# One unit of h and mixed x per tile, compact mixing weights and an eight-bit rescale on VectorE, in an adaLN + MX feed-forward kernel

## The diff under test

- A tile's unit is now `h` of the tile (1376 columns) and mixed x of the tile four ahead (512 columns), 1888 columns wide; the bunches on the side and unit x1 are gone, and all four units of w_down stand ahead of all tiles.
- Ten mixes are done ahead of the tiles and one after the gate and up products of each of tiles 0 to 21. The weights of the mix are kept as `aggT`, 32 columns wide; a mix is four 32 x 32 matmuls at four positions in the array in place of one 128 x 128 matmul.
- ScalarE no longer converts eight bits to bf16. VectorE multiplies the eight-bit values by a float32 scale (one per group) and writes bf16; GpSimd does that for the 512 columns of mixed x, and scales up all 1888 columns.
- The ring of x has 3 bunches instead of 7, the staging ring 4 buffers instead of 3, the ring of transposed units 6 instead of 3.

```diff
 UNITS = ([("w", 0), ("w", 1), ("w", 2), ("w", 3), ("x", 0), ("w", 4), ("w", 5), ("d", 0), ("d", 1), ("d", 2),
-          ("t", 0), ("x", 1), ("t", 1), ("d", 3)] + [("t", t) for t in range(2, TILES)])
+          ("d", 3)] + [("t", t) for t in range(TILES)])
...
+def with_c(p):
+    return is_tile(p) and UNITS[p][1] + AHEAD < TILES
...
 def pool_parts(p):
-    g = width(p) // GROUP
-    if p == LASTP:
-        return []
-    if is_tile(p + 1):
-        return [(0, 16), (16, g)] if g > 43 else [(0, g)]
-    return [(0, g // 2)]
+    first, last = span(p)
+    if with_c(p):
+        return [(0, XG), (XG, last)]
+    if not is_tile(p) or p == LASTP:
+        return [(first, (first + last) // 2)]
+    return [(first, last)]
...
-MIXES = {0: 4, 1: 4, 2: 4, 3: 3, 4: 3, 5: 2}
-def mixes_before(j):
-    return EARLY + sum(MIXES.get(i, 0) for i in range(j))
+def c_before(t):
+    return min(EARLY + t, TILES)
...
-        def scaled_down(eng, v, by):
-            g = by.shape[1]
-            return eng.tensor_tensor(pairs(v), pairs(v), by.unsqueeze(2).broadcast_to([P, g, GROUP // 2, 2]), ALU.mult)
+        def scaled_down(eng, p, g0, g1):
+            return eng.tensor_tensor(groups(q16[:, p % 3, g0 * GROUP:g1 * GROUP]),
+                                     groups(q8[:, p % 2, g0 * GROUP:g1 * GROUP]),
+                                     wide(sc[:, p % 3, g0:g1]), ALU.mult)
...
+            def scale_down_c(p):                      # GpSimd
+                pool.wait_ge(sc_r, p + 1)
+                pool.wait_ge(cast_r, p + 1)
+                pool.wait_ge(turn_r[p % 3], turn_count(p - 3))
+                scaled_down(pool, p, 0, XG).then_inc(downc_r, 1)
+            for p in range(LASTP + 1):
+                if p > 0 and with_c(p - 1):
+                    scale_down_c(p - 1)
+                pool.wait_ge(inv_r, p + 1)
...
+                for g0, g1 in pool_parts(p):
+                    scaled_up(pool, p, g0, g1).then_inc(up_pool, 1)
...
-            def convert(p):                           # ScalarE
-                w = width(p)
-                act.wait_ge(round_r, p + 1)
-                if p >= 3:
-                    act.wait_ge(turn_r[p % 3], turn_count(p - 3))
-                act.activation(q16[:, p % 3, 0:w], q8[:, p % 2, 0:w], ACT.Copy).then_inc(conv_r, 1)
...
+            for t in range(TILES):                    # ScalarE
+                p = FIRST + t
+                for s in range(3):
+                    silu(t, s)
+                for i in range(c_before(t), c_before(t + 1)):
+                    evict_mixed(i)
+                scales(p)
...
+            for t in range(TILES):                    # VectorE
+                p = FIRST + t
+                if t >= 4:
+                    add_x(t - 4)
+                gate(t, 0)
+                if with_c(p):
+                    maxima(p, 0, XG)
+                gate(t, 1)
+                gate(t, 2)
+                maxima(p, XG, span(p)[1])
+                scale_up(p - 1)
+                cast(p - 1)
+                scale_down(p - 1)
...
             def mix(i):                               # TensorE
...
-                pe.matmul(mixed(i)[:, :], bd[:, i, :], x_tile(i),
-                          start=True, stop=True).then_inc(mix_r, 1)
+                for bl in range(BT):
+                    rows = slice(C * bl, C * bl + C)
+                    last = pe.matmul(mixed(i)[rows, :], aggT[rows, i, :], X[rows, i // BUNCH % XRING, i % BUNCH, :],
+                                     start=True, stop=True, tile_position=(C * bl, C * bl))
+                last.then_inc(mix_r, 1)
```

More of the change, by code:

```diff
@@ L14 @@
 FC = (F + P - 1) // P
+QC = DC + FC
 ROWS = FC
@@ L18, with span, vector_part, max_count @@
 WG = WIDE // GROUP
+XG = D // GROUP
+QMAX = 240.0
 SLICES = [512, 512, 352]
 OFF = [0, 512, 1024]
-QMAX = 240.0
 BUNCH = 4
 BUNCHES = TILES // BUNCH
-XRING = 7
-EARLY = 12
-HALF = 0, WG // 2
+XRING = 3
+CRING = 8
+AHEAD = 4
+EARLY = 10
+STAGES = 4
+QRING = 6
 UNITS = ([("w", 0), ("w", 1), ("w", 2), ("w", 3), ("x", 0), ("w", 4), ("w", 5), ("d", 0), ("d", 1), ("d", 2),
-          ("t", 0), ("x", 1), ("t", 1), ("d", 3)] + [("t", t) for t in range(2, TILES)])
+          ("d", 3)] + [("t", t) for t in range(TILES)])
 AT = {unit: p for p, unit in enumerate(UNITS)}
+FIRST = AT["t", 0]
 LASTP = len(UNITS) - 1
 def is_tile(p):
-    return 0 <= p <= LASTP and UNITS[p][0] == "t"
-def width(p):
+    return UNITS[p][0] == "t"
+def with_c(p):
+    return is_tile(p) and UNITS[p][1] + AHEAD < TILES
+def span(p):
     kind, n = UNITS[p]
     if kind == "w":
-        return 2 * D if n == 0 else 4 * D
-    return WIDE if kind == "x" else F
+        return 0, (2 if n == 0 else 4) * XG
+    if kind == "x":
+        return 0, WG
+    return 0 if with_c(p) else XG, XG + F // GROUP
 def pool_parts(p):
-    g = width(p) // GROUP
-    if p == LASTP:
-        return []
-    if is_tile(p + 1):
-        return [(0, 16), (16, g)] if g > 43 else [(0, g)]
-    return [(0, g // 2)]
-def pool_groups(p):
-    return pool_parts(p)[-1][1] if pool_parts(p) else 0
+    first, last = span(p)
[4 more added lines that the diff above has]
+    return [(first, last)]
 def pool_count(p):
     return sum(len(pool_parts(i)) for i in range(p + 1))
+def vector_part(p):
+    return pool_parts(p)[-1][1], span(p)[1]
 def vector_count(p):
-    return sum(pool_groups(i) < width(i) // GROUP for i in range(p + 1))
+    return sum(vector_part(i)[0] < vector_part(i)[1] for i in range(p + 1))
+def max_count(p):
+    return sum(2 if with_c(i) else 1 for i in range(p + 1))
+def tiles_with_c(p):
+    return sum(with_c(i) for i in range(p + 1))
 def turns(p):
@@ L125, in adaln_mx_ffn @@
         X = sb("X", [P, XRING, BUNCH, D], f32)
-        stage = sb("stage", [P, 3, WIDE], f32)
+        CX = sb("CX", [P, CRING, D], f32)
+        stage = sb("stage", [P, STAGES, WIDE], f32)
         wT = sb("wT", [P, 2 * DC, ROWS * P], bf16)
         wdT = sb("wdT", [P, FC, D], bf16)
-        XT = sb("XT", [P, 2, BUNCH * DC, P], bf16)
-        QT = sb("QT", [P, 3, FC, P], bf16)
-        S = sb("S", [P, 3, F], f32)
+        XT = sb("XT", [P, BUNCH * DC, P], bf16)
+        QT = sb("QT", [P, QRING, QC, P], bf16)
+        S = sb("S", [P, 3, D + F], f32)
         yo = sb("yo", [P, 4, D], f32)
@@ L136, in adaln_mx_ffn @@
         ex = sb("ex", [P, 2, WG], i16)
-        sc = sb("sc", [P, 3, WG, 2], bf16)
         inv = sb("inv", [P, 2, WG], f32)
+        sc = sb("sc", [P, 3, WG], f32)
         q8 = sb("q8", [P, 2, WIDE], f8)
         q16 = sb("q16", [P, 3, WIDE], bf16)
[L142 to L147, removed]
         ex_bias = sb("ex_bias", [P, 1], f32)
@@ L189, in mixed @@
         def mixed(i):
-            if i < EARLY:
-                return MIXED[i % 4]
-            return Y if i < mixes_before(3) and i % 2 else CP
+            return MIXED[i % 4] if i < EARLY else CP
         def summed(t):
-            return CP if t >= 5 and t % 2 else Y
+            return CP if t >= TILES - 4 and t % 2 else Y
         cond_in, cw_in, cb_in = sem("cond_in"), sem("cw_in"), sem("cb_in")
         mlp_in = [sem(f"mlp_in{n}") for n in range(3)]
-        stage_in = [sem(f"stage_in{n}") for n in range(3)]
+        w_in = [sem(f"w_in{n}") for n in range(6)]
+        d_in = [sem(f"d_in{n}") for n in range(DC)]
         x_in = [sem(f"x_in{n}") for n in range(BUNCHES)]
@@ L219, in adaln_mx_ffn, with values, scaled @@
         block = ctx.enter_context(nc.Block())
[L221 to L227, removed]
-            kind, n = UNITS[p]
+        def values(p, g0, g1):
+            kind, n = UNITS[p]
+            if kind == "t":
+                if g1 <= XG:
+                    return CX[:, (n + AHEAD) % CRING, g0 * GROUP:g1 * GROUP]
+                return S[:, n % 3, g0 * GROUP:g1 * GROUP]
+            return scaled(p, g0, g1)
+        def scaled(p, g0, g1):
+            kind, n = UNITS[p]
+            a, b = g0 * GROUP, g1 * GROUP
+            if kind == "t":
+                return S[:, n % 3, a:b]
             if kind == "x":
[L230 to L233, removed]
+                return CX[:, 0:BUNCH, :].rearrange("p t d -> p (t d)")[:, a:b]
+            if kind == "d":
+                return S[:, n, a:b] if n < 3 else stage[:, 2, a:b]
+            return stage[:, n % STAGES, a:b]
         def groups(ap):
             return ap.rearrange("p (g j) -> p g j", j=GROUP)
-        def pairs(ap):
-            return ap.rearrange("p (g j k) -> p g j k", j=GROUP // 2, k=2)
         def upper(ap):
@@ L264, in load_rows @@
                     if n == 0:
-                        sp.dma_start(rows[:, 0, m, :], w[0:P, :]).then_inc(stage_in[i], 16)
+                        sp.dma_start(rows[:, 0, m, :], w[0:P, :]).then_inc(w_in[n], 16)
                     elif n < 5:
@@ L268, in load_rows @@
                         sp.dma_start(rows[:, :, m, :],
-                                     w[r * P:(r + 2) * P, :].rearrange("(r p) d -> p r d", p=P)).then_inc(stage_in[i], 16)
```

(157 more changed lines are left out.)

202 lines of the change are left out of this document (42 added, 160 removed).

## What the kernel has to compute

```python
h   = gelu(gelu(embedding @ W0 + b0) @ W1 + b1)
att = softmax(h @ W2 + b2)                              # 128 x 8
agg_w = einsum('bk,koi->boi', att, weight)              # a 32 x 32 mixing matrix for each of 128 samples
c   = einsum('boi,bih->boh', agg_w, x) + (att @ bias_k)[:, :, None]   # "mixed x", 128 x 32 x 512

def mx_qdq(v):      # groups of 32 along the last axis
    scale = 2 ** (floor(log2(max|v| of the group)) - 7)
    q = (v / scale rounded to 4 exponent and 3 mantissa bits, clipped)
    return q * scale

g = mx_qdq(c) @ mx_qdq(w_gate).T                        # 512 -> 1376
u = mx_qdq(c) @ mx_qdq(w_up).T
out = x + mx_qdq(silu(g) * u) @ mx_qdq(w_down).T        # 1376 -> 512
```

## The kernel as it stood

| | |
|---|---|
| median of three runs | 348.98 us |
| profiled execution, its own time | 347.02 us |
| its span in the profile | 345.0 us |
| TensorE (PE) busy | 276.8 us, 80% |
| VectorE (DVE) busy | 271.7 us, 79% |
| ScalarE (ACT) busy | 193.9 us, 56% |
| GpSimd (POOL) busy | 141.9 us, 41% |
| mean granted TensorE clock | 0.951 |
| chain that ended last | PE 29%, DVE 28%, ACT 16%, issue 15%, DMA 4%, POOL 3% |

### Profiler output for the unedited kernel

One profiled execution on the slowest core, in us unless ns is written; L12 is line 12 of the kernel. 1 busy time (PEld: TensorE's weight loads), 2 busy tenths in 40 slices (PEclk: granted clock), 3 DMA queues, 4 the chain that ended last, 5 costly groups with the idle time before them and its releaser, 6 DMA issues.

```text
span 345.0 us, 3733 instructions
## 1 busy us (share of the span) xinstructions
PE 276.8 (80%) x1196; PEld 130.3 (38%) x1218; DVE 271.7 (79%) x306; ACT 193.9 (56%) x354; POOL 141.9 (41%) x79
## 2 busy tenths in 40 slices
PE   2357064467858989999999899989989999999946
PEld 1242021123413434454444344434434544444412
DVE  2668997768887637797999799789979979998871
ACT  2555989458666564656445655654564664465440
POOL 6420324122743325444564454555445424523400
PEclk9999558599989999999999999999999999999998
DMA  7789999996645125446653363485247356545534
GB/s 229 235 289 178 222 210 280 281 239 194 190 114 163 42 80 127 115 82 164 162 148 98 112 160 103 148 139 158 92 128 181 103 165 163 144 105 164 141 94 144
DMA packets 97868, 54.25 MB, mean 157 GB/s; under 512 B 81784, under 2 KB 82298, under 8 KB 97850
## 3 DMA queue, kind: packets, MB, share of 16 engines
q1 hardware_dynamic: 93044, 45.43, 53.6%
q10 hardware_dynamic: 4806, 8.59, 7.5%
HBM read 25.57 MB, written 8.39 MB: 98 GB/s over the span
## 4 chain that ended last, share of the span: by engine, by line
PE 29%; DVE 28%; ACT 16%; issue 15%; DMA 4%; POOL 3%; SPq 2%; POOLq 1%; ACTq 1%; DVEq 0%
DVE am L613 8%; PE G L786 7%; PE U L786 7%; DVE S L658 6%; ACT q L456 6%; PE Y L801 5%; DVE q L253 4%; PE CP L758 4%; PE CP L801 3%; ACT xq L462 3%; PE G L758 3%; ACT S L491 2%; DVE q L629 2%; DVE xq L253 2%; DVE xq L648 2%
## 5 line engine op out<-in xcount | busy, mean ns | idle before, releaser
L786 PE MATMUL U<-wT,XT 128*128 128x512 bf16 x383 | 136.0, 360 | 9.2 <-DMA XT<-q 8.7
L786 PE MATMUL G<-wT,XT 128*128 128x512 bf16 (+1 forms) x374 | 133.2, 360 | 9.8 <-DVE S L658 6.6
L249 POOL TENSOR_TENSOR S<-S,inv 128x1376 f32<-128x1376 f32 (+1 forms) x31 | 80.5, 2596 | 94.9 <-DVE q L253 88.5
L658 DVE TENSOR_TENSOR S<-S,U 128x512 f32<-128x512 f32 (+1 forms) x96 | 58.1, 627 | 23.0 <-ACT S L491 22.2
L456 ACT ACTIVATE q<-q 128x1376 bf16<-128x1376 fp8e4 (+2 forms) x44 | 62.6, 1422 | 9.3 <-DVE q L629 6.9
L427 ACT ACTIVATE ex<-am,ex_bias 128x43 int16<-128x43 int16 (+2 forms) x44 | 14.7, 334 | 87.9 <-DVE am L613 87.9
L786 PEld LDWEIGHTS G<-wT,XT 128*128 128x128 bf16 x384 | 37.8, 98 | 64.5 <-issue 12.5
L491 ACT ACTIVATE S<-G 128x512 f32<-128x512 f32 (+1 forms) x96 | 49.3, 542 | 15.0 <-PE U L786 15.0
L253 DVE TENSOR_TENSOR q<-q,sc 128x1376 bf16<-128x1376 bf16 (+2 forms) x44 | 41.0, 932 | 15.0 <-ACT q L456 14.9
L786 PEld LDWEIGHTS U<-wT,XT 128*128 128x128 bf16 x384 | 37.8, 98 | 39.0 <-issue 2.5
L613 DVE TENSOR_REDUCE am<-S 128x43 f32<-128x1376 f32 x32 | 50.7, 1586 | 1.1
(11 more groups left out here) (79 smaller groups left out, 216.0 us busy)
## 6 DMA issues: line engine op xcount, KB each, us to landing
X<-in_x_dram ACTq DMA_DIRECT2D x8, 1024.0 KB, 7.1
yo<-in_x_dram SPq DMA_DIRECT2D x32, 256.0 KB, 2.7
out_dram<-yo SPq DMA_DIRECT2D x32, 256.0 KB, 2.0
stage<-in_L_ffn_w_down_dram SPq DMA_DIRECT2D x4, 688.0 KB, 5.2
stage<-in_L_ffn_w_gate_dram SPq DMA_DIRECT2D x4, 512.0 KB, 5.3
stage<-in_L_ffn_w_up_dram SPq DMA_DIRECT2D x4, 512.0 KB, 7.2
stage<-in_L_ffn_w_gate_dram SPq DMA_DIRECT2D x2, 256.0 KB, 2.8
stage<-in_L_ffn_w_up_dram SPq DMA_DIRECT2D x2, 256.0 KB, 4.2
```

What stands on the lines that cost most here:

```text
L249: return eng.tensor_tensor(groups(v), groups(v), by.unsqueeze(2).broadcast_to([P, g, GROUP]), ALU.mult)
L658: dve.tensor_tensor(hidden(t, s), hidden(t, s), U[s][:, 0:SLICES[s]], ALU.mult).then_inc(mul_r, 1)
L786: last = pe.matmul(bank[:, 0:w], xk, wT[:, m * DC + k, OFF[s]:OFF[s] + w], start=(k == 0), stop=(k == DC - 1))
```

## Timing with the edit

Change in run time: +3.2%.

The changed kernel took 354.94 us (median of four runs, 354.21 to 355.33); the kernel before took 346.75 us beside it (343.40 to 350.35). The ratio is 1.032, 95% interval 1.028 to 1.036: slower. The profiled execution took 354.21 us, its span is 352.2 us.

What follows compares the result with a forecast made beforehand. TensorE was taken as the floor, 7.02 us a tile before the added mix. From the profiled 347 us, plus 6, minus 13 and plus 9 gave 349, with a little for partial matmul overlap 353 us; 8 times in 10 between 337 and 384.

Steps and rivals of the forecast that it cites:

- "slower" the likeliest verdict: Whole kernel: chance 0.44 of slower by over 2%, 0.34 within 2%, 0.22 faster by over 2%.
- the head: Ahead of the tiles: the rescale of eleven weight and x units makes it about 6 us longer.
- the middle: Tiles 4 to 21: rise from 7.63 to 8.1 us a tile, plus 9 us.
- the end: The last ten tiles: stay near 7.6 us each.
- the 4 us kept for a partial overlap of the small matmuls: Mixes on TensorE: up to 1.2 us more in each of 18 tiles; a little included, raising 349 to 353 us.
- forecast 1591 ns for 1376 columns: VectorE's rescale with a one-per-group float32 factor: priced like the float32 multiply, 1591 ns against 883 ns in bf16.
- GpSimd's presence: VectorE in the tiles: 7 to 7.7 us a tile, most when GpSimd works beside it.
- Tiles 0 to 4: Lose mixes that wait on ScalarE, unit x1 and unit d3: 46 us become about 33, minus 13.
- The mean of 7.63 us: Kernel before: time a tile from the reduces of tiles 4 and 31, 206 us apart; baseline for tiles 4 to 21.
- the feared tail of 385 us: Mixes on TensorE: small matmuls run one after another, 3 us or more a mix; 18 tiles at 10 us, 385 us.
- The way to the other side: Not slower: TensorE at 7.9 and VectorE at 7.0 us; last ten tiles gain 0.6 us each, about 340 us.
- the 7 to 7.7 that the prediction had estimated: VectorE's time a tile in us, with the short maxima and the wider rounding.

## Afterwards

### Why the prediction was right in its total and wrong in its parts

The main cause of the slowdown is that the change lets GpSimd's scale-up start beside VectorE's rounding and rescale, and one of the two engines then waits for the whole instruction of the other: a rounding of 2048 columns took 2.76 us beside a scale-up of GpSimd and 1.23 us alone. One wait that makes GpSimd start after VectorE's rescale of the unit before, ahead of the tiles and in tile 0, took the changed kernel from 354.94 to 338.43 us, 2.1% faster than the kernel before (95% interval 1.2 to 3.0%) instead of 3.2% slower; with the same wait in the last three tiles too it took 335.21 us.

The prediction was 353 us with "slower" the likeliest verdict, and the kernel took 354.94. That the total came out is luck: against the profiled run the head was 7.4 us longer than its term, the middle 9.7 us shorter, the end 7.3 us longer, and the 4 us kept for a partial overlap of the small matmuls were not needed.

- **The head, forecast 6 us longer, was 13.4 us longer.** This step failed. It counted only the slower rescale of the eleven weight and x units, and left out that VectorE's rounding and rescale wait for GpSimd. With GpSimd made to wait instead, and the rescale as slow as ever, the head was 76.0 us long, against 75.6 in the kernel before: the waiting was 13.0 us, nearly all of the loss. The term that the sum did have came out too small and was then hidden. The rescale was sized rightly as an instruction (forecast 1591 ns for 1376 columns, measured 1.59 us), but units of 2048 columns take 2.29 us instead of 1.22, and the lone durations of the eleven units add up to 9.8 us more, not 6; leaving the slow rescale out of them (bf16 in its place) brought 11.3 us. The head could carry this work, and that of one more unit of w_down, because VectorE's idle time went: in the first 76 us VectorE was busy 54.9 us in the kernel before and 66.1 in the changed kernel with the wait. The prediction had GpSimd's presence lengthen VectorE's work in the tiles, where from tile 1 to tile 28 it did not, and left it out of the head, where it did.
- **Tiles 0 to 4, forecast 13 us shorter, were 12.8 us shorter.** Unit x1, unit d3 and the mixes that waited on ScalarE had stood there. Which of the three gave how much was not tested. The head took the whole of this gain back.
- **The middle, forecast 9 us longer, was 0.7 us shorter.** The period was sized rightly (8.1 forecast, 8.12 measured from tile 7 on), and its cause too, one mix a tile on a full TensorE: with the tile mixes cut to 32 of 512 columns the tiles took 7.26 us. The step that failed is the baseline. The mean of 7.63 us from tile 4 to 31 was applied to tiles 4 to 21, but the kernel before took 145.0 us for the 18 tiles from 4 to 22, 8.05 us each, the step from tile 4 to tile 5 alone 12.8, with the last mixes near it; its last nine took 6.80 each, less than TensorE's 7.02, since VectorE made up a lag there. The changed kernel's 144.2 us are 8.01 a tile, the same pace.
- **The last tiles, forecast unchanged, were 6.0 us longer from tile 22 to tile 31 and 1.3 after it**, in part for the same baseline (6.80 us before, VectorE's 7.24 after), in part because three rescales took 3.88, 3.88 and 2.70 us behind GpSimd instead of 1.59. Making GpSimd wait there brought 3.2 us. VectorE's 7.24 us a tile lie within the 7 to 7.7 that the prediction had estimated.
- **The small matmuls, the feared tail of 385 us, did not show.** In the tiles four of 32 x 32, in two passes each, took 1.06 us together, the large one 1.02. The Trainium skill (TensorE: Matmul & The Clock Gate, Part 3: Packing small matmuls — row/col tiling) says that tiles in different row groups run at the same time; the trace agrees for float32, with eight records in the time of two.
- **The way to the other side was named with the wrong lever.** The prediction's case for a faster kernel asked for shorter tiles (7.0 us on VectorE, 340 us in all). The kernel gets to 335.21 us with the middle tiles as they are, by making GpSimd wait ahead of them and in the last three.

Why the kernel before had little of this loss is read from its code and trace and was not tested by putting anything back into it. Its GpSimd holds a wait that the change left out. An excerpt:

```python
def ended(p):                       # kernel before, GpSimd, ahead of the scale-up of unit p
    if is_tile(p):
        pool.wait_ge(round_r, p)
    elif p >= 2:
        pool.wait_ge(down_r, p - 1)
```

A round of VectorE there is the maxima of a unit, scale-up and rounding of the unit before it, and the rescale of the one before that. From the third unit on, GpSimd could scale up the unit only when VectorE had ended that rescale, so not beside the rounding and rescale of the round. The second unit has no such wait, and in the units ahead of the tiles the rounding that stands beside it is the only one drawn out, 2.28 us for 1024 columns instead of the 0.69 that it took in the changed kernel with the wait (GpSimd, then VectorE):

```profile
14.69 2.07 POOL L249 TENSOR_TENSOR stage<-stage,inv 128x1024 f32<-128x1024 f32 x1 [1.92 <-ACT inv L430]
```

```profile
15.03 2.28 DVE L629 TENSOR_SCALAR q<-stage 128x1024 fp8e4<-128x1024 f32 x1
```

Its roundings of 2048 columns took 1.23 us throughout, and three scale-ups of VectorE 1.45 to 1.83 us instead of 1.22. Between 30 and 55 us the wait was not even the last: ScalarE, busy for 36.6 us of the 50 between 20 and 70 us with conversions and copies (13.6 in the changed kernel), gave out its factors later. In the changed kernel the middle tiles are safe for a like reason: GpSimd first rescales the 512 columns of mixed x, and that waits for VectorE's rounding. The weight and x units, tile 0 and tiles 29 to 31 have no such work before their scale-up, and these are the ones that lost time.

### What to carry to other kernels

When a change takes waits or work off a third engine, ask what now starts earlier, and beside what: here ScalarE's conversions and a wait of GpSimd went, the scale-up on GpSimd moved forward into VectorE's rounding, and 13.0 us ahead of the tiles were lost. Look for such blocking in the durations, not in the idle time: group one shape, compare its shortest and longest records, and lay the other engine's starts beside the long ones; then move the helper beside an instruction that it doesn't disturb, here the reduce. And take a baseline per tile from the very stretch that is to change, since a mean over all tiles hid 8.05 and 6.80 us behind 7.63.

### What the runs showed of the hardware

- Between a rounding or rescale of VectorE and a multiply of GpSimd, the one that came second waited for the end of the first: 0.07 us of precedence cost VectorE 2.29 us in one tile, and 0.05 us the other way cost GpSimd about 1.5 us in each tile of the middle (2.45 us recorded, 0.91 of it after VectorE's end). The record of the loser begins before it may work, and no idle time is shown.
- A gate multiply of VectorE, with one operand in the accumulation memory PSUM, and a GpSimd multiply did not lengthen each other (0.69 us at 239.15, 2.50 us at 238.84).
- The reduce of 2048 columns took 2.28 us with or without GpSimd's multiply beside it; a rounding to bf16 waited as one to eight bits did (both 2.76 us).
- A VectorE multiply of eight-bit by float32 values into bf16 ran at the float32 pace, 1.59 us for 1376 and 2.29 us for 2048 columns, against 0.88 and 1.22 us for bf16 values times bf16 factors.
